# Another order of the query stage, and the causal mask of the second attention on POOL for batches 1 to 3

## The diff under test

The query stage has another order on PE, ACT, DVE and POOL: work on the bias network is put between the first queries, tile 1 has its root by ACT and Newton too, ACT squares tile t + 1 before the root of tile t, and the scaled tiles have four buffers, two of them in the buffers of the exponentials 4 and 5. The keys of the first attention are formed in another PSUM bank. PE runs ten matmuls on zeros before the first transposes and two behind them. Turned queries 4 to 7 alternate with score chunks 0 to 3 of batch 0. In the second attention, batches 1 to 3 have no mask matmuls; POOL sets what the mask hides to zero behind the exponential, and the values wait for it.

```diff
+        warm = sb("warm", [P, S])
-        qn = [spread[...] for i in range(2)]
+        qn = [spread[...] for i in range(2)] + [pb[4], pb[5]]
 ...
 # POOL
+            pool.memset(warm[:], 0.0).then_inc(s["warm_ready"], 1)
 ...
+            def causal(b, *rounds):
+                for n in rounds:
+                    for i in range(2):
+                        pool.wait_ge(s["pair_act"], PAIR["s", b, n, i][2])
+                        exps = pb[2 * (0, 2, 1)[n] + i].rearrange("p (a q) -> p a q", a=(4, 8, 4)[n])[:, :, 0:P]
+                        pool.affine_select(out=exps, in_=exps, compare_op=ALU.is_ge, fill=0.0, base=0,
+                                           pattern=[[0, (4, 8, 4)[n]], [1, P]], channel_multiplier=-1).then_inc(s["masked"], 1)
 ...
             normalised(3)
+            causal(1, 0, 1)
             rstd_of_y(3)
+            causal(1, 2)
             rstd_of_x2(3)
+            causal(2, 0, 1, 2)
 ...
                 pool.tensor_tensor(quarter(x, h), quarter(x, h), quarter(x2, h), ALU.add).then_inc(s["xs_ready"], 1)
+                if h == 0:
+                    causal(3, 0, 1, 2)
                 pool.wait_ge(s["gates"], 20 * h + 6)
 ...
 # ACT, the steady part
-            query_root(4)
-            query_squares(5)
-            queries_out(2)
-            query_root(5)
-            query_squares(6)
-            queries_out(3)
 ...
+            query_squares(6)
+            query_root(5)
+            queries_out(1)
+            query_squares(7)
+            query_root(6)
+            queries_out(2)
 ...
-            weights(0, 0)
-            queries_out(6)
-            weights(0, 1)
-            queries_out(7)
+            for c in range(4):
+                weights(0, c)
+                queries_out(4 + c)
 ...
 # DVE
-                if t > 1:
-                    dve.wait_ge(s["q_turned"], t - 1)
+                if t > 3:
+                    dve.wait_ge(s["q_turned"], t - 3)
 ...
             x_stats(0)
-            x_stats(1)
+            bias_first()
             x_shifts(0)
             x_centred(2)
             x_centred(3)
-            bias_first()
-            x_shifts(1)
+            bias_norm(0, R_G0)
             dve.wait_ge(s["ld_cols"], 16)
             transposed(0)
-            bias_norm(0, R_G0)
+            bias_silu(0)
+            x_stats(1)
+            bias_transposed(0)
+            x_shifts(1)
+            bias_second()
+            query_sums(0)
 ...
 # PE
+            def warm_up(n):
+                for _ in range(n):
+                    mm(mb[:, 0:S], warm[:, 0:P], warm[:], start=True, stop=True)
 ...
+            warm_up(10)
             turn_x(0)
+            warm_up(2)
             pe.wait_ge(s["ld_wa"], 16)
-            queries(0)
-            turn_x(1)
+            query_half(0, 0)
             bias_turn(0)
-            keys_values(0)
+            query_half(0, 1)
 ...
-            scores(0, 0)
-            turn_queries(6)
-            scores(0, 1)
-            turn_queries(7)
+            for c in range(4):
+                scores(0, c)
+                turn_queries(4 + c)
             extra_scores(0)
 ...
 # PE, round2(b, n)
+                on_pool = b > 0
 ...
+                if on_pool:
+                    return
                 for r in range(4):
                     last = mm(halves(bank[r], len(heads))[:, :, 0:P], ident_bf[:], later_bf[...], ...)
 ...
 # PE, values2(b, g)
                 pe.wait_ge(s["pair_act"], PAIR["s", b, 1 + g, 1][2])
+                if b:
+                    pe.wait_ge(s["masked"], 6 * b - 2 + 2 * g)
```

More of the change, by code:

```diff
@@ L198, in adaln_ffn @@
         qsq = [o_raw[:, 4 * i:4 * (i + 1)].rearrange("p m i -> p (m i)").rearrange("p (h d) -> p h d", h=H) for i in range(2)]
-        qn = [spread[:, 4 * i:4 * (i + 1)].rearrange("p m i -> p (m i)") for i in range(2)]
+        qn = [spread[:, 4 * i:4 * (i + 1)].rearrange("p m i -> p (m i)") for i in range(2)] + [pb[4], pb[5]]
         xb = on[:, 0:B, :]
@@ L264, in adaln_ffn @@
         names = """ld_x ld_cols ld_rows ld_small ld_mask ld_wa ld_wb
-            ld_null xc_late consts zeroed cleared mask_ready shifts pos_ready
+            ld_null xc_late consts zeroed cleared warm_ready mask_ready shifts pos_ready
             bias_dve bias_pool bias_var bias_rstd bias_tanh_in bias_tanh bias_turn_in bias_turned bias_hT bias_mm1 bias_mm2
@@ L273, in adaln_ffn @@
             v2_zeroed v2_cleared sq_x_ready s64_raw newton
-            masks_ready ops_turned pair_act pair_dve qk2_chunk pv2_done o2_evac o2_turned rz2_ready ao_turned
+            masks_ready masked ops_turned pair_act pair_dve qk2_chunk pv2_done o2_evac o2_turned rz2_ready ao_turned
             aoT_ready wo_done x3_done
@@ L426, in query_newton @@
             def query_newton(t):
-                newton(t - 2 + (t > 2), qss[:, t], qroot[1][:, t], (qroot[2][:, t], qroot[3][:, t]), qin[:, t], s["qinv_ready"])
+                newton(t - (t < 4), qss[:, t], qroot[1][:, t], (qroot[2][:, t], qroot[3][:, t]), qin[:, t], s["qinv_ready"])
             pool.wait_ge(s["consts"], 1)
[L430 to L433, removed]
             for buf in (table[:], kvt[:, :, 2], px[:], ebx[:]):
@@ L436, in _ @@
             pool.memset(zeros[:], 0.0).then_inc(s["cleared"], 1)
-            keys_input(1)
[L438 to L443, removed]
+            rstd(mv_x[:, 0:4, 1], ln_eps, ve_x[:, 0:4], rs_x[:, 0:4], s["x_stat"], s["x_rstd"], s["x_var"], 0)
+            rstd(bmv[:, :, 1], ln_eps, bve[:], brs[:], s["bias_var"], s["bias_rstd"], s["bias_pool"], 0)
+            keys_input(0)
+            rstd(mv_x[:, 4:8, 1], ln_eps, ve_x[:, 4:8], rs_x[:, 4:8], s["x_stat"], s["x_rstd"], s["x_var"], 1)
+            rstd(bmv[:, :, 1], ln_eps, bve[:], brs[:], s["bias_var"], s["bias_rstd"], s["bias_pool"], 1)
+            query_roots(0)
+            keys_input(1)
+            for t in range(1, 4):
+                query_newton(t)
+            newton(3, kss[:].rearrange("p b t -> p (b t)"), kroot[1][:], (kroot[2][:], kroot[3][:]), kin[:].rearrange("p b t -> p (b t)"), s["kinv_ready"])
+            query_newton(4)
             pool.wait_ge(s["kv_read"], 5)
-            pool.wait_ge(s["qinv_ready"], 4)
+            pool.wait_ge(s["qinv_ready"], 5)
             for e in range(2):
@@ L449, in _ @@
             pool.wait_ge(s["kx_ready"], 2)
-            query_newton(4)
+            query_newton(5)
             later_windows(0)
-            query_newton(5)
+            query_newton(6)
             later_windows(1)
-            query_newton(6)
             query_newton(7)
@@ L530, in extra_keys_values_out @@
             def extra_keys_values_out():
-                act.wait_ge(s["kv_proj"], 3)
+                act.wait_ge(s["kv_proj"], 4)
                 act.wait_ge(s["cleared"], 1)
@@ L535, in keys_out @@
             def keys_out(h):
-                act.wait_ge(s["kv_proj"], 4 + h)
+                act.wait_ge(s["kv_proj"], 3 + 2 * h)
                 act.wait_ge(s["shifts"], 1)
-                nc_.activation(kT[:, T * h:T * (h + 1), 0:S], halves(zb, T), ACT.Copy, scale=qk_scale[:, 0:1]).then_inc(s["kv_read"], 1)
+                nc_.activation(kT[:, T * h:T * (h + 1), 0:S], halves(mb, T), ACT.Copy, scale=qk_scale[:, 0:1]).then_inc(s["kv_read"], 1)
             def key_norms():
-                act.wait_ge(s["kv_read"], 3)
+                act.wait_ge(s["kv_read"], 4)
                 act.wait_ge(s["ld_null"], 16)
@@ L552, in query_root @@
             def query_root(t):
-                root(t - 2 + (t > 2), qss[:, t], "qss_ready", t + 1, qroot[0][:, t], qroot[1][:, t])
+                root(t - (t < 4), qss[:, t], "qss_ready", t + 1, qroot[0][:, t], qroot[1][:, t])
             def query_squares(t):
@@ L567, in _ @@
             centred(0)
-            centred(1)
             bias_tanh(0)
             query_squares(0)
+            centred(1)
+            query_squares(1)
             keys_values_out(0)
-            query_squares(1)
             bias_tanh(1)
+            nc_.preload_act_table_set("natural_log_exp_and_others")
+            query_root(1)
+            query_squares(2)
             keys_values_out(1)
-            nc_.preload_act_table_set("natural_log_exp_and_others")
-            query_squares(2)
+            bias_table()
+            query_squares(3)
+            query_root(2)
+            keys_out(0)
             extra_keys_values_out()
-            keys_out(0)
-            bias_table()
+            key_norms()
+            query_squares(4)
+            query_root(3)
             keys_out(1)
-            query_root(2)
-            key_norms()
-            query_squares(3)
+            root(3, kss[:].rearrange("p b t -> p (b t)"), "kss_ready", 1, kroot[0][:], kroot[1][:])
+            query_squares(5)
+            query_root(4)
             queries_out(0)
-            root(1, kss[:].rearrange("p b t -> p (b t)"), "kss_ready", 1, kroot[0][:], kroot[1][:])
-            query_root(3)
-            query_squares(4)
+            query_squares(6)
```

(123 more changed lines are left out.)

## The computation

```python
xn = ln(x, g_norm)
q = (xn @ Wq).reshape(b, n, 16, 64).transpose(0, 2, 1, 3)     # b = 4, n = 256
kv = xn @ Wkv                                                  # one head of keys and values
q = l2norm(q) * q_scale;  k = l2norm(k) * k_scale
sim = einsum('bhid,bjd->bhij', q, k) * 8 + rel_pos_bias(...)   # bias: three layers, ln and silu, on 2n - 1 positions
attn = softmax(where(causal, neg, sim))
y = ln(einsum('bhij,bjd->bhid', attn, v) @ Wout, g_out)
...
q, k, v = rms(heads(h @ wq.T)), rms(heads(h @ wk.T)), heads(h @ wv.T)   # 16 heads of 8
scores = where(tril, q @ k.T * 8 ** -0.5, -inf)
ao = softmax(scores) @ v @ wo.T
...                                                            # then gates and four experts
```

## Baseline

| | |
|---|---|
| median of 3 runs | 239.4 us (238.96 to 239.41) |
| the profiled execution's own time | 238.76 us |
| its span | 237.0 us |
| PE busy | 207.7 us (88%) |
| DVE busy | 140.1 us (59%) |
| ACT busy | 117.8 us (50%) |
| POOL busy | 75.4 us (32%) |
| chain that ended last | PE 65%, ACT 14%, DVE 12%, issue 4% |
| mean granted TensorE clock | 0.998 |

### Its profile

How to read it: one execution, slowest core, us unless ns; L and a number is a source line. 1 busy time by engine, 2 the same in 40 slices (tenths; PEclk the granted TensorE clock), 3 DMA queues, 4 the chain that set the end, 5 groups by cost and what they waited for, 6 DMA issues and landing times.

```text
span 237.0 us, 4482 instructions
## 1 busy us (share of the span) xinstructions
PE 207.7 (88%) x1790; PEld 139.2 (59%) x1790; DVE 140.1 (59%) x306; ACT 117.8 (50%) x167; POOL 75.4 (32%) x133
## 2 busy tenths in 40 slices
PE   0387899779989999999998879988989999999995
PEld 0243355434434447534855756855666899999884
DVE  2849778847087197499664283553843465346524
ACT  2434797786465562377116257528656723324230
POOL 3736446423000293394066137110304030031000
PEclk9999999999999999999999999999999999999999
DMA  6910065000002504300700700000000000000000
GB/s 229 404 60 1 6 172 192 0 1 0 3 0 65 118 0 101 82 3 2 168 12 6 177 1 3 3 0 0 3 4 3 0 0 24 1 0 24 25 0 22
DMA packets 5920, 11.33 MB, mean 48 GB/s; under 512 B 792, under 2 KB 4988, under 8 KB 5132
## 3 DMA queue, kind: packets, MB, share of 16 engines
q1 hardware_dynamic: 5900, 11.06, 16.4%
HBM read 10.42 MB, written 0.63 MB: 47 GB/s over the span
## 4 chain that ended last, share of the span: by engine, by line
PE 65%; ACT 14%; DVE 12%; issue 4%; DMA 2%; POOL 1%; ACTq 0%; DVEq 0%; POOLq 0%
PE banks L1597 14%; PE banks L1343 10%; PE banks L1311 7%; PE banks L1371 6%; PE banks L1361 5%; PE banks L1456 5%; ACT probs L632 4%; ACT probs L675 3%; PE banks L1635 3%; PE banks L1649 3%; DVE qss L789 3%; PE banks L1460 2%; ACT o_raw L559 2%; PE banks L1401 2%; DMA x<-in_x 2%
## 5 line engine op out<-in xcount | busy, mean ns | idle before, releaser
L964 DVE TENSOR_TENSOR probs<-probs,eb 128x1024 f32<-128x1024 f32 x24 | 31.5, 1349 | 5.0 <-ACT probs L632 4.8
L675 ACT ACTIVATE probs<-banks,shift 128x1024 f32<-128x1024 f32 x24 | 25.7, 1111 | 13.8 <-PE banks L1460 13.8
L632 ACT ACTIVATE probs<-banks,key_shift,kin 128x1024 f32<-128x1024 f32 x24 | 28.0, 1200 | 6.2 <-PE banks L1364 4.5
L1311 PE MATMUL banks<-qt,kT 64*128 64x512 f32 x96 | 25.9, 632 | 2.3 <-ACT probs L632 2.2
L1343 PE MATMUL banks<-probs,kvt 128*64 128x512 f32 (+1 forms) x128 | 23.3, 496 | 0.0
L461 POOL TENSOR_TENSOR o_raw<-o_raw,spread 128x256 f32<-128x256 f32 x16 | 15.2, 985 | 23.8 <-DMA spread<-softmax_inverse_sums 23.8
L1242 PE MATMUL banks<-wa,on 128*128 128x512 f32 x32 | 17.1, 662 | 1.4 <-DVE on L775 1.0
L1456 PE MATMUL banks<-qt 32*128 32x256 f32 (+1 forms) x256 | 13.9, 341 | 3.9 <-DVE qt L954 2.0
L1597 PE MATMUL banks<-keys_space,wb 128*128 128x256 f32 x72 | 17.3, 382 | 0.0
L708 ACT ACTIVATE o_raw<-banks 128x512 f32<-128x512 f32 x12 | 7.2, 598 | 19.5 <-PE banks L1597 19.5
L1343 PEld LDWEIGHTS banks<-probs,kvt 128*64 128x64 f32 x128 | 7.8, 137 | 12.9 <-issue 12.9
(11 more groups left out here) (220 smaller groups left out, 397.8 us busy)
## 6 DMA issues: line engine op xcount, KB each, us to landing
spread<-softmax_inverse_sums SPq DMA_DIRECT2D x8, 512.0 KB, 5.6
eb<-bias_table SPq DMA_DIRECT2D x4, 512.0 KB, 6.2
wb<-in_wb SPq DMA_DIRECT2D x1, 1842.0 KB, 9.3
wa<-in_wa SPq DMA_DIRECT2D x1, 1192.0 KB, 6.3
x<-in_x SPq DMA_DIRECT2D x1, 512.0 KB, 3.7
out<-x SPq DMA_DIRECT2D x4, 128.0 KB, 1.9
rows<-in_rows SPq DMA_DIRECT2D x1, 456.0 KB, 4.4
softmax_inverse_sums<-zin SPq DMA_DIRECT2D x16, 4.0 KB
```

The source lines that it names most:

```text
L632: nc_.activation(pb[c], sc[:, 1024 * (c % 2):1024 * (c % 2 + 1)], ACT.Exp, bias=key_shift[:, b, k:k + 1], scale=kin[:, b, k:k + 1]).then_i ...
L675: nc_.activation(pb[2 * (0, 2, 1)[n] + i], pair_of(("s", b, n, i)), ACT.Exp, bias=shift2[:, 3:4]).then_inc(s["pair_act"], 1)
L964: v.tensor_tensor(p, p, w, ALU.mult).then_inc(s["mult_done"], 1)
L1311: last = mm(out.rearrange("p (m i) -> p m i", m=rhs.shape[1]), lhs, rhs, start=True, stop=True)
```

## Measured

Faster: a run takes 1.2% less time than it did.

| | before | after |
|---|---|---|
| median | 239.39 us (238.79 to 240.48, 6 runs) | 236.94 us (235.05 to 237.62, 6 runs) |
| ratio | | 0.9878 (0.9832 to 0.9923) |
| the profiled execution's own time and span | 238.76, 237.0 us | 235.19, 233.5 us |
| DVE busy | 140.1 us | 144.2 us |
| POOL busy | 75.4 us | 88.8 us |

The kernel became faster by 2.45 us. The six times after lie on levels. Two are near 235.1 us, with a mean granted TensorE clock of 1.000; one is 236.37 at 0.993; three are near 237.6 at 0.986. The profiled execution is one of the first level, so its trace shows the kernel without that loss.

A forecast was written before the change was run, and what follows sets the result against it. The prediction took the query stage as bound by a 2.87 us loop through ACT and DVE, and the second attention's chain as carrying 4.4 us of mask matmuls. 239.4 - 2.5 - 2.2 = 234.7, with some held back 235.0 us, range 231.8 to 238.0.

The forecast's parts named there:

- the first term: Query stage: 4.5 us from an earlier last scaling, 2 us handed back by the alternation, 2.5 us gained.
- the second: Second attention: mask matmuls' 4.4 us go, POOL passes and a later gate exponent cost some; 2.2 us gained.
- The last scaling 4.5 us earlier: Query stage: a faster tile loop, warm-up matmuls and split bias work end DVE's last scaling 4.5 us earlier.
- a faster loop: Query stage: next squares ahead of the root and four buffers bring a tile from 2.87 to about 2.6 us.
- the alternation hands back 2 us: Batch 0 scores: four turned tiles alternate instead of two, each round about 2.2 us on ACT, losing 2 us.
- the loop of 2.87 us: Query stage: squares on ACT, sums on DVE, root on ACT, then next squares; 2.87 us a tile until the values.
- The warm-up, forecast at 1.8 us: First query matmuls: four took 3.65 us, the next four 1.88, so warm-up matmuls should give back 1.8 us.
- 4.4 us gained by the mask matmuls, 2.2 given back to POOL: Second attention: mask matmuls, 10.4% of 42 us of chain, all go; POOL waits and later gates leave 2.2 us gained.
- a later exponent of the gates: Second attention: the gate exponent comes later with the mask on POOL and may cost 0.8 us.
- The price of a 128x1024 pass: POOL mask in second attention: 1.0 us for a wide tile, estimated from a POOL copy of 1.04 us.
- The forecast's way to end slower: Loop stays 2.87 us, alternation costs 4.4 against 2.9 us gained, POOL passes eat the masks' 4.4: 241 us; slower 0.07.
- its extra rounds: Batch 0 alternation: two more rounds of exponential and copy on ACT, costing 4.4 us in full.

## Looking back

### Why the prediction was right, and where its steps were not

The forecast gave 2.5 us of gain to the new query stage and 2.2 us to the mask on POOL, 235.0 us in all, with a range of 231.8 to 238.0. The kernel went from 239.39 to 236.94 us, inside the range and 2 us above the forecast. That it comes so near is luck in part: the first term was too small and the second far too large.

**The main cause of the measured outcome is the new query stage.** Put in alone, with the mask left to TensorE, it brought the kernel to 235.2 us beside 239.06 (ratio 0.9848), 3.6 us gained by the ratio and 3.9 by the medians. The first product of the first attention's exponentials with the values starts at 52.5 instead of 55.8 us.

**The last scaling 4.5 us earlier: right, and for the wrong reason.** The forecast wanted it from a faster loop (2.6 instead of 2.87 us for each tile of queries) and an earlier start. DVE's scaling of the last tile starts at 41.41 instead of 46.44 us, 5.0 us earlier. But from the fourth sum of squares to the eighth 37.96 - 26.00 = 11.96 us passed, against 43.28 - 31.79 = 11.49 before. The sums of the keys, 1.1 of the 11.96, moved in between; without them a tile takes 2.7 us. The lead is there at the fourth sum already (26.00 against 31.79). The warm-up made up to 2.7 us of it: without it the last scaling starts at 44.08. The rest lies in the new order of the first work, which no run took apart.

**The step that failed first: that an earlier scaling is an earlier query stage, and that the alternation hands back 2 us.** The forecast let the loop of 2.87 us go on until the values. In the kernel before it ends at the fifth turned tile (41.98 us), and then a tile is turned by TensorE and copied by ACT through one PSUM buffer, 2.26 us each. In the new kernel the first tile is turned at 30.42 us, where it was 30.43, because the new order puts the sixth projection ahead of it, and the fourth at 39.16, where it was 39.11. From there on the 2.26 us are the pace. So 5 us on DVE move the extra scores, which follow the last turned tile, by only 50.97 - 50.35 = 0.6 us. The other 2.7 us are the alternation: chunks of scores fill TensorE's waits for the copies. With the alternation alone undone, the values start at 54.95 us, 2.5 us later, and the span grows from 233.5 to 235.9 us. The alternation alone, on the kernel before with two buffers, gives nothing (ratio 1.0049), as the scaling then waits for the turned tiles.

**The warm-up, forecast at 1.8 us, is worth more in place.** Without the matmuls on zeros the first four records of the projections take 3.96 instead of 2.12 us, and the kernel is 2.6 us slower in runs of the same clock. Warm-up and alternation undone one at a time take back 2.6 and 2.4 us, together more than the 3.3 us of the stage. So either their effects overlap or the rest of the new order costs time of its own; no run has both undone.

**The step that failed in the second part: 4.4 us gained by the mask matmuls, 2.2 given back to POOL.** With no mask of either kind in batches 1 to 3 the kernel took 231.9 us, 3.3 below that with TensorE's mask. The 4.4 us, the share of these matmuls in the chain, were a third too large, since other waits grow where they are gone: the one for the exponentials before the scores of batch 2 from 0.65 to 1.07 us. And POOL's passes give back not 2.2 but all 3.3 us (spans of 233.5 with them and 230.2 without). The forecast had nothing in batch 1, 0.6 us in batch 2, 0.8 in batch 3 and 0.8 for a later exponent of the gates. Measured are 0.9, 1.4 and 0.8 us, and nothing for the gates: from the first expert layer to the end it is 53.4 us with the passes and without. The price of a 128x1024 pass was near, 1.09 instead of 1.0 us. What was misjudged:

- DVE waits for POOL's passes. In batch 1 the two norm products take 1.60 instead of 0.76 us together, and a small operation before them 0.59 instead of 0.23; each time the operation that is held up ends right behind a pass. These operations of batch 1 lie on the chain that ended last, ahead of the output statistics. A tiny operation of the gates takes 0.93 instead of 0.17 us, which costs nothing. The Trainium skill, "GPSIMD Engine Reference", Specifications, says that this engine shares its SBUF interfaces with VectorE and contends with instructions in a 2-port mode or with two SBUF inputs. The products agree. The operation on the gates has one tensor as input, and no run shows its mode.
- In batch 2 nothing hides the pass. The values wait 1.36 us, and without the passes the trace shows no wait there. The pass before them takes 1.30 us beside DVE's products, not 1.09.
- TensorE's granted clock falls to 0.50 in some executions. In a profiled one with the POOL mask alone, 32 matmuls behind these waits took 2.79 us instead of 1.51. Every kernel with POOL's passes had such runs (mean clock 0.993, 0.986, once 0.972, some 1.2 us a step); none of the 4 runs with the new query stage alone, of the 4 without any mask, and of 10 with the old stage and the alternation had a clock under 0.997. This is why the median is 236.94 and not the 235.1 us of the profiled execution: the POOL mask alone gave a ratio of 1.0021, and on top of the new query stage the medians differ by 1.7 us (236.94 and 235.2) and the ratios by 0.003, 0.7 us. That the three runs near 237.6 us fell in the same place as in the profiled one was not seen, as they left no trace.

**The forecast's way to end slower** had the loop at 2.87 us a tile, and POOL's passes eating the whole of the mask's gain. The first came nearly true (2.7 us), the second did. It was wrong in that the alternation costs its extra rounds: it gained 2.7 us instead, and this saved the outcome.

### What to carry to other kernels

When a stage hands tiles over through one buffer, time the hand-over first (here 1.06 + 1.01 + 0.19 us of waits a tile): an engine ahead of it that finished 5 us earlier moved the end by 0.6, while work placed into the hand-over's waits moved it by 2.7. A move of work off the busiest engine has to be priced where the result is awaited and on the engines whose operations are held up beside the new one; here 3.3 us of matmuls became 3.3 us of waits, of TensorE and of DVE. And a wait put on TensorE can cost twice: once itself (1.36 us), and in some executions once more by the clock (1.3 us).

### What the runs showed of the hardware

- The granted clock reads 1.00 in the windows of the first 16 us even where TensorE's work takes twice as long: in the kernel before the first four records of the projections took 3.65 us and the next four 1.88 at the same reading. Only the durations show the cold start. How long it lasts varies between executions of like kernels: in the profile of the kernel before the transposes at 14.09 us already took 0.60, in that with the alternation alone those at 14.24 us still took 1.06. The turning of the first tile then started at 32.20 instead of 30.43 us.
- A fall of the mean granted clock by 0.007 goes with about 1.2 us: 235.1, 236.4 and 237.6 us at 1.000, 0.993 and 0.986. The same waits and the same 0.64 us of work in 2 us brought a fall in one profiled execution and none in another.
- POOL's pass over 128x1024 took 1.09 us and one over 128x512 0.64; the longest of the eighteen, beside DVE's products, took 1.30.
- DVE's sum of 128x512 took 0.69 us beside a pass and without one. Its products and several operations on 128x16 and 128x64 were held up, and ended 0.02 to 0.28 us behind the end of a pass.
